# Graph attention over a 4096-node adjacency: ScalarE divides the rows, VectorE adds x and makes the table products that GpSimd made

## The chip, the cores and the metric

One core of one Trainium2 chip runs the kernel. The metric is the device time of one execution in microseconds (us); less is better. The profile is of one execution, and its span (first to last recorded instruction) is a little shorter than that execution's device time.

## The reference

x is 4096 x 128, adj is a 4096 x 4096 int32 matrix of zeros and ones. Cut to what matters:

```python
h = maximum(layernorm(x), 0)
H = h @ W_w.T + W_b
e = (H @ a_src)[:, None] + (H @ a_dst)[None, :] + a_b
e = where(adj == 0, -inf, e); e = where(e >= 0, e, 0.2 * e)
out = x + softmax(e, axis=1) @ H
```

Since exp(leaky(s+t)) is exp(s)exp(t) where s+t >= 0 and exp(0.2s)exp(0.2t) elsewhere, the kernel makes two tables of rows of H, one multiplied by exp(t) (B), one by exp(0.2t) (D), selects entries with 0/1 masks (edge and sign), and multiplies masks by tables on TensorE. Column 0 of H is a constant, so the row sum comes out of the same product. Each table is kept as an f16 high part and an f16 low part.

## The kernel before

**Staging.** Work is cut into 8 supersteps (`m`, also `ss`) of 512 destination rows. Each has 8 steps `c` over 512 source nodes. In a step TensorE does 32 matmuls of 258 columns (4 row groups `g` x 4 `k` x high mask and low mask, L993 and L995). All eight PSUM banks are accumulators. A flag chooses this fast path or a general one; the fast path runs here.

**What a step needs.** A half-tile of adjacency (1 MB of int32, loaded by two DMAs from SP and two from GpSimd's queue, ring of 4) is converted to one byte per entry by ScalarE (`bytes_of`, L417), transposed by VectorE (`turn`, L512) for the *next* superstep, and combined with sign bits into the masks. The sign bits of the 4 `k` are shared: ScalarE makes the first one or two (L375), VectorE the rest (L645); `ACT_SIGNS` and, in superstep 0, `BUILD_SIGNS` say how many ScalarE makes for even and odd `c`. Two VectorE instructions then make the low and the high mask (`masks_of`, L653 and L656). Masks lie in a ring of 4; `steps_used` tells ScalarE and VectorE that TensorE has done with a slot. A load into a ring slot is issued by SP (L269, issue at L243) and by GpSimd (L870, issue at L852) when `raw_converted` says that the slot was converted.

**The table build (superstep 0).** For each `c`, `products(c)` multiplies four tiles of H by the two columns of exponentials into a ring of `PRODS` = 3; VectorE makes `products(0)` (L662), GpSimd the other seven (L877, two instructions each, and between them the issue of the loads). ScalarE's `tables_hi(c)` (L397) rounds them to f16, VectorE's `tables_lo(c)` (L669) makes the low part and raises `D_ready`. TensorE's step `c` of superstep 0 waits for the masks, which VectorE makes after `tables_lo(c)` (step with `build=True`, L720 to L736).

**Between supersteps.** In step r = 9 (`EVICT`, counted from the superstep before) ScalarE (L430) and VectorE (L716) empty the eight banks, four pairs, and TensorE's next superstep waits for `banks_free` group by group. In step r = 6 (`DIVIDE`) VectorE adds the two halves (L741), takes the reciprocals of the row sums (L744), and multiplies each of the four groups by its reciprocal and by the scales `e_bc` (L748, four instructions of 128 elements). GpSimd's `residual(m)` (L887, four instructions) adds x and raises `res_ready`; SP's `store(m)` (L258) waits for that. GpSimd has these additions and its loads in one order written out by hand (L891 to L906). The last superstep has its own end (`finish`, L752) on VectorE, which the change leaves alone.

**Start.** ScalarE makes the signs of steps 0 and 1 (L380, L382), spreads, converts half-tile 5 and then makes the exponentials `BD_col` (L386, L387), which raise `BD_ready`; VectorE's `products(0)` waits for it.

## Time and profile before

| what | value |
|---|---|
| device time, median of 3 | 306.7 us (305.6 to 309.91) |
| the profiled execution's device time | 308.33 us |
| its span | 306.7 us |
| granted TensorE clock, mean over the span | 0.989 |
| PE busy | 265.8 us, 87% |
| VectorE (DVE) busy | 277.2 us, 90% |
| ScalarE (ACT) busy | 228.8 us, 75% |
| GpSimd (POOL) busy | 106.3 us, 35% |
| DMA moved | 71.64 MB |

The profiled execution took 1.6 us more than the median; its span and that median are the same number by chance. A busy share is a mean over stages: superstep 0 with the table build lies between about 50.6 and 92.6 us, supersteps 1 to 6 take about 30 us each, the last one ends at about 302 us, and `finish` and the last stores follow it.

### The profile page before, as it was taken

The numbers are of one execution on the slowest core, as the hardware profiler recorded it, in microseconds if no ns is written. First come the engines' busy times: TensorE is split into PE (matmuls) and PEld (weight loads), VectorE is DVE, ScalarE is ACT, GpSimd is POOL, SyncE is SP. The second block draws the span as 40 slices with busy tenths as digits, with TensorE's granted clock in tenths as the row PEclk, the third lists the DMA queues.
The fourth block names the chain that finished last, engine by engine and source line by source line (L and its number), as shares of the span: only waits on it lengthen the run. The fifth ranks groups of instructions, "written<-read, shape, count | busy, mean of one in ns | idle before, by whom it ended". The sixth has DMA issues, their size and how long they took to land. (4 is left out here: it accounts for less than half of the span.)

```text
span 306.7 us, 6888 instructions
## 1 busy us (share of the span) xinstructions
PE 265.8 (87%) x2230; PEld 225.0 (73%) x2230; DVE 277.2 (90%) x618; ACT 228.8 (75%) x243; POOL 106.3 (35%) x174
## 2 busy tenths in 40 slices
PE   0699684666898997999999999999999899999993
PEld 0688462555677875788888888877888788888883
DVE  2988689999999979999999999899999998999955
ACT  3098988986839788897989789787978898853311
POOL 0914143777304324133632363244333340110200
PEclk9999978999999999999999999999999999999999
DMA  7999999999985999999999999999999999010101
GB/s 214 237 290 290 289 291 276 222 286 225 235 184 127 267 304 307 291 240 305 311 304 239 316 308 296 259 305 300 288 264 319 304 298 243 1 34 2 32 6 37
DMA packets 23649, 71.64 MB, mean 234 GB/s; under 512 B 4945, under 2 KB 5329, under 8 KB 23633
## 3 DMA queue, kind: packets, MB, share of 16 engines
q1 hardware_dynamic: 12656, 36.78, 44.5%
q0 software_dynamic: 10240, 33.56, 40.3%
q10 hardware_dynamic: 736, 1.11, 1.3%
q8 instruction: 6, 0.10, 0.1%
q14 instruction: 11, 0.08, 0.1%
HBM read 69.34 MB, written 2.10 MB: 233 GB/s over the span
## 5 line engine op out<-in xcount | busy, mean ns | idle before, releaser
L993 PE MATMUL ps<-BD,hi_mask 128*128 128x258 f16 x992 | 224.5, 274 | 21.3 <-DVE hi_mask L656 13.3
L995 PE MATMUL ps<-BD,lo_mask 128*128 128x258 f16 x992 | 224.5, 275 | 0.0
L993 PEld LDWEIGHTS ps<-BD,hi_mask 128*128 128x128 fp8e4 x992 | 97.6, 98 | 41.0 <-issue 27.4
L417 ACT ACTIVATE adj<-raw 128x2048 fp8e4<-128x2048 int32 x56 | 105.7, 1900 | 15.1 <-DMA raw<-in_adj 13.6
L852 POOL DMA_DIRECT2D raw<-in_adj x120 | 68.5, 574 | 136.1 <-ACT adj L417 113.1
L995 PEld LDWEIGHTS ps<-BD,lo_mask 128*128 128x128 fp8e4 x992 | 97.0, 98 | 14.7
L375 ACT ACTIVATE lo_mask<-s_bc,H 128x512 int8 (+1 forms) x100 | 79.9, 856 | 9.9 <-PE ps L995 9.9
L645 DVE TENSOR_SCALAR lo_mask<-s_bc,nt_col 128x512 uint8 (+1 forms) x156 | 75.3, 547 | 0.6 <-issue 0.6
L653 DVE SCALAR_TENSOR_TENSOR lo_mask<-AT,lo_mask 128x512 uint32<-128x512 uint32 x64 | 48.3, 754 | 4.3 <-ACT lo_mask L375 3.4
L512 DVE STREAM_TRANSPOSE AT<-adj 128x256 uint32<-128x256 uint32 x128 | 48.5, 417 | 3.3 <-ACT adj L417 2.4
L656 DVE SCALAR_TENSOR_TENSOR hi_mask<-AT,lo_mask 128x512 uint32<-128x512 uint32 x64 | 49.3, 770 | 2.2
L887 POOL TENSOR_TENSOR res<-attn,x_sb 128x128 f32<-128x128 f32 x28 | 15.6, 585 | 32.1 <-DVE attn L748 17.3
L430 ACT ACTIVATE ga<-ps,AC_col 128x258 f32<-128x258 f32 x28 | 13.3, 474 | 17.9 <-PE ps L995 17.9
L877 POOL TENSOR_TENSOR xn<-H,BD_col 128x516 f32<-128x516 f32 x14 | 18.2, 1318 | 14.0 <-issue 8.8
L716 DVE SCALAR_TENSOR_TENSOR acc<-ps,AC_col,ga 128x258 f32<-128x258 f32 x28 | 11.7, 476 | 0.3 <-ACT ga L430 0.3
L397 ACT ACTIVATE BD<-xn 128x1032 f16<-128x1032 f32 x8 | 8.6, 1069 | 4.5 <-POOL xn L877 4.2
L524 DVE BATCH_NORM_STATS2 stats<-x_sb 128x6 f32<-128x128 f32 x32 | 6.9, 279 | 4.5 <-DMA x_sb<-in_x 4.5
L669 DVE TENSOR_TENSOR BD<-xn,BD 128x1032 f16<-128x1032 f32 x8 | 9.9, 1244 | 0.2 <-ACT BD L397 0.2
L953 PEld LDWEIGHTS ps<-w_aug,AT 128*128 128x128 f32 x64 | 8.0, 191 | 2.8 <-issue 1.4
L914 PE MATMUL ps<-small,Ws 128*128 128x128 f32 x1 | 0.4, 447 | 10.7 <-DVE bias_bc L551 10.7
L474 ACT ACTIVATE ga<-ps,AC_col 128x258 f32<-128x258 f32 x4 | 1.9, 477 | 10.2 <-PE ps L1011 10.2
L953 PE MATMUL ps<-w_aug,AT 128*128 128x130 f32 x64 | 8.6, 278 | 1.1 <-ACT AT L341 1.1
(102 smaller groups left out, 141.0 us busy)
## 6 DMA issues: line engine op xcount, KB each, us to landing
raw<-in_adj SPq DMA_DIRECT2D x120, 256.0 KB, 8.8
raw<-in_adj POOLq DMA_DIRECT2D x120, 256.0 KB, 9.9
BD<-in_adj SPq DMA_DIRECT2D x8, 256.0 KB, 21.8
BD<-in_adj POOLq DMA_DIRECT2D x8, 256.0 KB, 25.2
out<-res SPq DMA_DIRECT2D x28, 64.0 KB, 8.3
x_sb<-in_x ACTq DMA_DIRECT2D x8, 128.0 KB, 4.7
x_sb<-in_x SPq DMA_DIRECT2D x8, 128.0 KB, 4.8
out<-res SPq DMA_DIRECT2D x6, 32.0 KB, 1.6
```

The source lines that it names most:

```text
L375: last = nc.scalar.activation(signs[:, k], s_bc[:, bass.ds(ss * 512, 512)], ACT.Sign, bias=H[:, K * c + k, T_:T_ + 1])
L417: nc.scalar.activation(adj8[:, r % RING, :], raw[:, r % RING].rearrange("p s j -> p (s j)"), ACT.Sign, saturate=False).then_inc(raw_conver ...
L512: last = V.transpose(at_v[:, parity, r // 2, 2 * (r % 2) + i], adj8[:, r % RING, 1024 * i:1024 * i + 1024].bitcast(u32) .rearrange("p (c b ...
L645: last = V.tensor_scalar(signs[:, k], s_bc[:, bass.ds(ss * 512, 512)], nt_col[:, K * c + k:K * c + k + 1], ONE8, ALU.is_lt, ALU.mult)
L653: V.scalar_tensor_tensor(out=lo_mask[:, r % RING], in0=adjT, scalar=EDGE, in1=lo_mask[:, r % RING], op0=ALU.bitwise_and, op1=ALU.bitwise_a ...
L656: V.scalar_tensor_tensor(out=hi_mask[:, r % RING], in0=adjT, scalar=EDGE, in1=lo_mask[:, r % RING], op0=ALU.bitwise_and, op1=ALU.bitwise_x ...
L852: pool.dma_start(home[B * q:B * q + B, h % RING], adj_q[c, k, pair, q]).then_inc(landed[h % RING], 16)
L877: last = nc.gpsimd.tensor_tensor(prod[:, c % PRODS, part], H[:, K * c:K * c + K, 0:PAD], BD_col[:, part, K * c:K * c + K].unsqueeze(2).to_ ...
L887: nc.gpsimd.tensor_tensor(res[:, k, :], attn[:, k, :], x_sb[:, bass.ds(4 * m + k, 1), :].rearrange("p o f -> p (o f)"), ALU.add).then_inc( ...
L953: last = T.matmul(ps[:, 2 + i % 3, a * (F + 2):(a + 1) * (F + 2)], hT[:, P * t:P * t + P], w_aug[:], start=True, stop=True)
L993: T.matmul(ps[:, g, 0:2 * PAD], his[:, k, P * g:P * g + P], tables[:, K * c + k, 0], start=first, stop=final)
L995: last = T.matmul(ps[:, 4 + g, 0:2 * PAD], los[:, k, P * g:P * g + P], tables[:, K * c + k, 1], start=first, stop=final)
```

## The change

ScalarE gets a function `divide(m)` that multiplies the four groups by their reciprocals (four instructions, r = 6). VectorE's `divide(m)` ends after the reciprocals; a new `add_residual(m)` after step r = 7 multiplies all four groups by `e_bc` in one instruction of 128 x 512 and adds x in another. GpSimd's `residual` goes. `products(1)` to `products(7)` go from GpSimd to VectorE: 1 stands between the transposes of half-tiles 5 and 6, 2 ahead of step 1, 3 to 7 in the build steps 1 to 5. In the build, ScalarE makes three signs instead of two for odd `c`. GpSimd keeps its loads alone.

```diff
-    BUILD_SIGNS = (2, 2)
+    BUILD_SIGNS = (2, 3)
...
             def tables_hi(c):
-                if c == 0:
-                    act.wait_ge(prod_ready, 1)
-                else:
-                    act.wait_ge(prod_by_pool, c)
+                act.wait_ge(prod_ready, c + 1)
...
+                def divide(m):
+
+                    act.wait_ge(divisors_ready, m)
+                    act.wait_ge(res_ready, 4 * m)
+                    for k in range(K):
+                        nc.scalar.activation(attn[:, k, :], tot[:, k, 1:PAD], ACT.Copy,
+                                             scale=tot[:, k, PAD:PAD + 1]).then_inc(attn_ready, 1)
...
                 with act.Fori(1, C - 2) as m:
                     for r in range(LEAD, LEAD + 8):
                         step(m, r)
+                        if r == DIVIDE:
+                            divide(m)
...
-            def products():
+            def products(c):
                 for part in range(2):
-                    last = V.tensor_tensor(prod[:, 0, part], H[:, 0:K, 0:PAD],
-                                           BD_col[:, part, 0:K].unsqueeze(2).to_broadcast([P, K, PAD]), ALU.mult)
+                    last = V.tensor_tensor(prod[:, c % PRODS, part], H[:, K * c:K * c + K, 0:PAD],
+                                           BD_col[:, part, K * c:K * c + K].unsqueeze(2).to_broadcast([P, K, PAD]),
+                                           ALU.mult)
                 last.then_inc(prod_ready, 1)
...
             dve.wait_ge(BD_ready, 1)
-            products()
+            products(0)
             turn_first(5)
+            products(1)
             turn_first(6)
...
                     if build:
+                        if c + 2 < C:
+
+                            dve.wait_ge(D_ready, c)
+                            products(c + 2)
                         tables_lo(c)
...
                     V.reciprocal(tot[:, :, PAD], tot[:, :, 0]).then_inc(divisors_ready, 1)
-                    dve.wait_ge(divisors_ready, m + 1)
-                    dve.wait_ge(res_ready, 4 * m + 4)
-                    for k in range(K):
-                        V.scalar_tensor_tensor(out=attn[:, k, :], in0=tot[:, k, 1:PAD],
-                                               scalar=tot[:, k, PAD:PAD + 1], in1=e_bc[:],
-                                               op0=ALU.mult, op1=ALU.mult).then_inc(attn_ready, 1)
+
+                def add_residual(m):
+
+                    dve.wait_ge(attn_ready, 4 * m + 4)
+                    V.tensor_tensor(attn[:], attn[:], e_bc[:].unsqueeze(1).to_broadcast([P, K, F]),
+                                    ALU.mult).then_inc(scaled_rows, 1)
+                    dve.wait_ge(scaled_rows, m + 1)
+                    dve.wait_ge(res_stored, 64 * m + 64)
+                    V.tensor_tensor(res[:], attn[:], x_sb[:, bass.ds(4 * m, 4), :], ALU.add).then_inc(res_ready, 4)
...
                             step(m, odd, r)
+                            if r == DIVIDE + 1:
+                                add_residual(2 * pair + (1 - odd))
...
-                def products(c):
...
-                def residual(m):
...
                 pool.sem_inc(res_ready, 4)
-                pool.wait_ge(BD_ready, 1)
-                products(1)
-                products(2)
-                for c in range(PRODS, C):
-                    loads(0, EARLY + c - PRODS, EARLY + c - PRODS + 1)
-                    products(c)
-                loads(0, EARLY + C - PRODS, ADDED)
+                loads(0, EARLY, ADDED)
                 with pool.Fori(0, FULL) as m:
-                    residual(m)
                     loads(m, ADDED, ADDED + 8)
-                residual(FULL)
                 loads(FULL, ADDED, 8 * (C - FULL))
```

`divide` and `add_residual` are called at the same r in supersteps 6 and 7 too.

## Rows read from the trace of the kernel before

**Rows 1.** The page: busy shares, then the span in 40 slices, tenths busy (DMA).
```profile
PE 265.8 (87%) x2230; PEld 225.0 (73%) x2230; DVE 277.2 (90%) x618; ACT 228.8 (75%) x243; POOL 106.3 (35%) x174
...
DMA  7999999999985999999999999999999999010101
```
**Rows 2.** Windows, cut at supersteps: us; busy of PE, PEld, DVE, ACT, POOL; clock; DMA.
```profile
50.60:92.60 42.00, 31.49 (x256) 25.29 (x256) 40.88 (x60) 31.56 (x32) 21.68 (x26) 0.96 0.98 229
...
92.80:125.90 33.10, 29.42 (x256) 24.65 (x257) 29.89 (x65) 27.17 (x26) 11.38 (x22) 1.00 0.94 263
125.90:155.20 29.30, 29.29 (x262) 25.51 (x263) 28.73 (x64) 25.44 (x25) 11.51 (x20) 1.00 1.02 285
...
184.20:214.70 30.50, 29.11 (x256) 24.80 (x256) 28.53 (x63) 25.59 (x25) 11.85 (x20) 1.00 1.03 289
```
**Rows 3.** Timeline of PE: start, us, instruction, [idle before <-releaser].
```profile
69.61 0.27 PE L993 MATMUL ps<-BD,hi_mask 128*128 128x258 f16 x1 [1.91 <-DVE hi_mask L656]
...
117.17 0.27 PE L993 MATMUL ps<-BD,hi_mask 128*128 128x258 f16 x1 [1.52 <-DVE hi_mask L656]
121.55 0.27 PE L993 MATMUL ps<-BD,hi_mask 128*128 128x258 f16 x1 [0.63 <-DVE hi_mask L656]
125.91 0.27 PE L993 MATMUL ps<-BD,hi_mask 128*128 128x258 f16 x1 [0.63 <-DVE acc L716]
```
**Rows 4.** Groups of VectorE in 44 to 80 us: xcount | busy us, mean ns.
```profile
L656 DVE SCALAR_TENSOR_TENSOR hi_mask<-AT,lo_mask 128x512 uint32<-128x512 uint32 x6 | 8.7, 1456 | 0.2
...
L645 DVE TENSOR_SCALAR lo_mask<-s_bc,nt_col 128x512 uint8<-128x512 f32 x11 | 7.0, 682 | 0.6 <-issue 0.6
L653 DVE SCALAR_TENSOR_TENSOR lo_mask<-AT,lo_mask 128x512 uint32<-128x512 uint32 x6 | 6.1, 1024 | 0.2
...
L595 DVE TENSOR_SCALAR adj<-BD 128x2048 uint8<-128x2048 int32 x1 | 2.1, 2065 | 0.0
```
**Rows 5.** The same forms elsewhere: min/median/max ns (L653, L645), group (L595).
```profile
L653 DVE SCALAR_TENSOR_TENSOR lo_mask<-AT,lo_mask x64: 639/692/2680, 49.1 to 292.0; 128x512 uint32<-128x512 uint32 x64
...
L645 DVE TENSOR_SCALAR lo_mask<-s_bc,nt_col x23: 492/511/543, 224.7 to 257.2; 128x512 uint8<-128x512 f32 x23
...
L595 DVE TENSOR_SCALAR adj<-raw 128x2048 uint8<-128x2048 int32 x2 | 2.4, 1217 | 0.0
```
**Rows 6.** Timeline of VectorE: masks and products in the build, a gap.
```profile
40.97 1.30 DVE L662 TENSOR_TENSOR xn<-H,BD_col 128x516 f32<-128x516 f32 x2
...
43.78 0.77 DVE L512 STREAM_TRANSPOSE AT<-adj 128x256 uint32<-128x256 uint32 x2 [0.83 <-ACT adj L323]
...
53.23 2.68 DVE L653 SCALAR_TENSOR_TENSOR lo_mask<-AT,lo_mask 128x512 uint32<-128x512 uint32 x1
```
**Rows 7.** Timeline of POOL: products that lie over them, and a residual.
```profile
53.29 2.06 POOL L877 TENSOR_TENSOR xn<-H,BD_col 128x516 f32<-128x516 f32 x2
...
117.03 1.69 POOL L887 TENSOR_TENSOR res<-attn,x_sb 128x128 f32<-128x128 f32 x4
```
**Rows 8.** Timeline of VectorE: signs beside a residual, signs without, the division.
```profile
116.94 2.51 DVE L645 TENSOR_SCALAR lo_mask<-s_bc,nt_col 128x512 uint8 x2
...
202.00 1.14 DVE L748 SCALAR_TENSOR_TENSOR attn<-tot,e_bc 128x128 f32<-128x128 f32 x4
203.06 1.32 DVE L645 TENSOR_SCALAR lo_mask<-s_bc,nt_col 128x512 uint8 x3
...
206.24 0.91 DVE L645 TENSOR_SCALAR lo_mask<-s_bc,nt_col 128x512 uint8 x2
```
**Rows 9.** Groups of nearest forms: xcount | busy us, mean ns.
```profile
L741 DVE TENSOR_TENSOR tot<-acc 128x516 f32<-128x516 f32 x7 | 4.8, 688 | 0.0
...
L334 ACT ACTIVATE xn<-x_sb,shift,rstd 128x128 f32<-128x128 f32 x16 | 6.5, 481 | 0.0
```
**Rows 10.** Waits of ScalarE over the span: us in total, times, longest.
```profile
ACT ga L430 <- PE ps L995: 17.9, 26, 3.8
...
ACT adj L417 <- DMA raw<-in_adj: 13.6, 14, 2.3
```

More of the change, by code:

```diff
@@ L190, in graph_attention_kernel @@
         prod_ready = sem("prod_ready")
-        prod_by_pool = sem("prod_by_pool")
         tables_hi_ready = sem("tables_hi_ready")
@@ L211, in graph_attention_kernel @@
         attn_ready = sem("attn_ready")
+        scaled_rows = sem("scaled_rows")
         res_ready = sem("res_ready")
@@ L465, in _ @@
                         step(m, r)
+                        if r == DIVIDE:
+                            divide(m)
                 for r in range(LEAD, LEAD + 8):
                     step(C - 2, r, turn=r < 8)
+                    if r == DIVIDE:
+                        divide(C - 2)
                 for r in range(LEAD, 8):
                     step(C - 1, r, turn=False)
+                    if r == DIVIDE:
+                        divide(C - 1)
                 for k in range(K):
@@ L776, in _ @@
                 dve.wait_ge(AC_ready, 1)
+                products(2)
                 step(0, 0, 1, build=True, turned=False)
@@ L799, in _ @@
                         step(m, m % 2, r, turned=m < C - 2 or r < 8)
+                        if r == DIVIDE + 1:
+                            add_residual(m - 1)
                 for r in range(LEAD, 8):
@@ L803, in _ @@
                     step(C - 1, 1, r, turned=False)
+                    if r == DIVIDE + 1:
+                        add_residual(C - 2)
                 finish(C - 1)
@@ L870, in loads @@
                         load(r, m + r // 8, r % 8 // 2, r % 2)
-                def products(c):
-                    if c >= PRODS:
-                        pool.wait_ge(D_ready, c - PRODS + 1)
-                    for part in range(2):
-                        last = nc.gpsimd.tensor_tensor(
-                            prod[:, c % PRODS, part], H[:, K * c:K * c + K, 0:PAD],
-                            BD_col[:, part, K * c:K * c + K].unsqueeze(2).to_broadcast([P, K, PAD]), ALU.mult)
-                    last.then_inc(prod_by_pool, 1)
-                def residual(m):
-                    pool.wait_ge(res_stored, m * 64 + 64)
-                    for k in range(K):
-                        pool.wait_ge(attn_ready, 4 * m + (k + 1))
-                        nc.gpsimd.tensor_tensor(res[:, k, :], attn[:, k, :],
-                                                x_sb[:, bass.ds(4 * m + k, 1), :].rearrange("p o f -> p (o f)"),
-                                                ALU.add).then_inc(res_ready, 1)
-                pool.sem_inc(res_ready, 4)
-                pool.wait_ge(BD_ready, 1)
-                products(1)
-                products(2)
-                for c in range(PRODS, C):
-                    loads(0, EARLY + c - PRODS, EARLY + c - PRODS + 1)
-                    products(c)
-                loads(0, EARLY + C - PRODS, ADDED)
+                pool.sem_inc(res_ready, 4)
+                loads(0, EARLY, ADDED)
                 with pool.Fori(0, FULL) as m:
-                    residual(m)
                     loads(m, ADDED, ADDED + 8)
-                residual(FULL)
                 loads(FULL, ADDED, 8 * (C - FULL))
-                nc.gpsimd.drain()
-                for m in range(FULL + 1, C - 1):
-                    residual(m)
         @block.tensor
```

## The prediction

> **What bounds the kernel now.** I read the page first, then the windows cut at the supersteps, then the idle stretches of PE and what ended them, and last the timelines of VectorE, GpSimd and ScalarE around those stretches.
>
> The page [rows 1] shows VectorE at 90% and TensorE at 87%, with the DMA engines at nine tenths until nearly nine tenths of the span. Three resources are close to their limits, so the shares alone do not name the bound. The windows [rows 2] do. A superstep needs about 29 us of PE: PE is busy 29.29 of 29.30 us in the second one. The build superstep took 42.0 us with PE busy for 31.5 of them and VectorE for 40.9, so VectorE sets its length. The first superstep behind it took 33.1 us, 3.8 more than the next; a later one took 30.5. From there to the end PE is nearly never idle. Time can come back in two places only: where VectorE holds up the build, and where PE waits in the supersteps after it.
>
> PE's waits [rows 3] are of two kinds. Some end with the second mask: 1.91 us in the build (one of six rows of the kind there), 1.52 and 0.63 us at 117 and 121.5 us. Others end with VectorE's emptying of the first bank pair: 0.63 us at 125.91, and three more of about 0.6 us in later supersteps.
>
> What makes VectorE late is visible beside it. In the build the mask instruction of 0.69 us took 2.68 us [rows 5, 6] while GpSimd's products ran from 53.29 for 2.06 us [rows 7]. Later, two signs took 2.51 us where such a pair takes 0.91 us [rows 8], beside GpSimd's residual at 117.03 [rows 7]. So VectorE instructions that read two tensors, and signs, are held up while GpSimd reads and writes SBUF.
>
> **The build, step by step.** Relief from GpSimd: in 44 to 80 us the six L656 took 1456 ns on average, the six L653 1024 ns, eleven L645 682 ns and one L595 2065 ns [rows 4]. Undisturbed they take about 690, 692, 511 and 1217 ns [rows 5] (L656 is the same form as L653). That is 6 x 0.77 + 6 x 0.33 + 11 x 0.17 + 0.85 = 9.3 us of VectorE time given back.
>
> The Trainium skill ("SBUF — State Buffer", section "SBUF: two separate sides") says that VectorE and GpSimd take a shared port pair as an exclusive lock, and that the one that comes second "fully blocks". The trace agrees as far as 2.68 against 0.69 us goes. By the rule alone, every microsecond of GpSimd's products in the build could have cost VectorE one, which would be more than the 9.3 us counted here; the rows show only what I counted, so the sum keeps 9.3.
>
> Products moved in: seven pairs. The pair for c = 0 was recorded as 1.30 us with its overlap [rows 6] and holds VectorE for 1.22 us from its start to the next instruction's. 7 x 1.22 = 8.5 us. They all lie on VectorE, which is the path. One is partly free: `products(1)` stands where VectorE idled 0.83 us for a conversion by ScalarE [rows 6]. I take 0.8 us as given back. The product ring asks `products(c + 2)` to wait for `D_ready` of tables that VectorE itself made a step earlier, so that wait is over at once. `tables_hi(r + 1)` on ScalarE now follows a product that was made a whole VectorE step (about 5 us) before the low part needs it, against a ScalarE need of 1 us; that is hidden.
>
> Signs moved out: for c = 1, 3, 5, 7 VectorE makes one sign instead of two. Three cost 1.32 us and two 0.91 us [rows 8], so one is worth 0.41 us, four 1.6 us. ScalarE takes four more of about 0.7 us each. From c = 3 on it has room, being busy 31.6 of 42 us in the build [rows 2]. The one for c = 1 does not: it stands before the exponentials `BD_col` (L386), and VectorE's first product starts at 40.97 [rows 6], directly when they are ready. That costs 0.7 us.
>
> Build sum: 9.3 + 0.8 + 1.6 - 8.5 - 0.7 = 2.5 us saved. Bounds: if the products run like a pair of L741 without overlap (2 x 0.69, 9.7 us in all) and the gap is not filled, 0.5 us; if the seven pairs cost 7.5 us because they overlap better with their neighbours, and the late exponentials hide behind the half-tile that arrives anyway, 4.3 us.
>
> **The division and x, per superstep.** VectorE loses the four L748, which hold it 1.06 us from 202.00 to 203.06 [rows 8], and gains two instructions of 128 x 512. The nearest row is L741 with 516 elements, 688 ns [rows 9]; two make 1.4 us. Net 0.3 us more. In exchange it is no longer held up by `residual`: 1.60 us at 116.94 [rows 8], and between 0.75 and 1.8 us at each of the six other places, 7.7 us in all seven. So VectorE is 0.8 us lighter in each superstep, and, what matters more, the masks of steps 6 and 7 come 1.1 and then up to 2.7 us earlier, since x is added after them.
>
> ScalarE takes four instructions of 128 x 128 from SBUF to SBUF. The nearest row is L334: 16 of them, 6.5 us busy, 0.41 us each [rows 9], so 1.6 us per superstep. Its busy time goes from 25.5 to 27.1 us in about 29.5 [rows 2]. What hides it are ScalarE's own waits: 13.6 us for arriving half-tiles and 17.9 us for PE's groups [rows 10], some 4 us per superstep, one of the first kind mostly directly behind the place of `divide`. Queued behind `divide` on ScalarE are the conversion of half-tile 7, the signs of step 7 and then the emptying of the banks; VectorE's transpose and mask wait for these. Without that cover it would cost the full 1.6 us in each of seven supersteps. The reciprocals are ready before ScalarE gets there (VectorE makes them ahead of its step 6, at which ScalarE is ahead of it), so its new wait is short. GpSimd's queue only loses work: its loads no longer stand behind products or residuals. SP's `store` waits for `res_ready`, now raised after VectorE's step 7, about 2 us later than before, but its next load is not due until the conversion behind `EVICT`, some 7 us later; nothing is late there.
>
> What it is worth on PE: in superstep 1, the wait of 1.52 us falls to about 0.45 (mask 1.06 us earlier) and that of 0.63 us goes [rows 3]: 1.7 us. The waits of 0.6 us at the banks, four of them, end with VectorE's arrival there; if it comes 0.8 us earlier they would go, 2.5 us in all, but by then ScalarE and the half-tiles may be the later ones. I count half, 1.2 us. Bounds for this part: a loss of 1 us, if ScalarE is late in a few supersteps, up to a gain of 5 us, if all of PE's waits after 100 us (some 6 us) but one go.
>
> **Sum.** 2.5 + 1.7 + 1.2 = 5.4 us. The profiled execution has a span of 306.7 and a device time of 308.33 us, 1.6 outside the span, so such an execution would take 302.9. It was 1.6 us over the median of the runs shown; against the median of 306.7 the forecast is 301.3 us.
>
> **Rivals.**
>
> *The half-tiles or ScalarE take the later gain.* The DMA engines are busy at 1.02 or more in every window after the first superstep [rows 2], that is, a superstep of 29.3 to 30.5 us also is what its 8 MB take. What PE saves after 93 us then comes back as waits for conversions. For it: the busy DMA row and ScalarE's 13.6 us of waits for arrivals. Against it: PE begins the last superstep some 12 us after the last half-tile has come, so there is a lead to eat. Then only the build's 2.5 us and a little stay: 303 to 306 us. Chance 0.27.
>
> The Trainium skill ("SBUF — State Buffer", section on the bandwidth-pool intuition) gives about 358 GB/s from HBM to one core. At that figure the loads, as an estimate, would leave more room than this rival allows; the engines' busy share here speaks for less room, and I keep to it.
>
> *All of VectorE's relief arrives.* PE runs without gaps from 93 us, and the build saves its upper bound: 4.3 + 5 us, so 296 to 299 us. For it: VectorE is the last releaser of all of PE's waits in [rows 3]. Against it: ScalarE at 27.1 of 29 us leaves little to spare. Chance 0.12.
>
> *ScalarE becomes the bound (slower).* If its 1.6 us are not absorbed, every superstep ends that much later: 306.7 - 2.5 + 7 x 1.6 = 315 us. It decides once ScalarE's idle time per superstep, now about 4 us, falls below the jitter of the arrivals. In the window from 155 us ScalarE went into the emptying of the banks without any wait once, which speaks for it; that it still had 4 us of idle time in that superstep, and that its lateness there is made up between the four groups, where it waits 0.4 us three times, speaks against it. Chance 0.04; another 0.07 for a weaker form that gives back everything, 306 to 312 us.
>
> **How the numbers follow.** Forecast as summed, 299 to 303 us: 0.50. The others as given. A difference of 2%, 6.1 us, is about what a measurement of this kernel can tell from no change. Faster by more (under 300.6 us) needs the second rival or the lower half of the forecast's own range: 0.12 + 0.25 = 0.37. Slower by more: 0.04. Within: 0.59. The range from 297 to 306 us leaves out a part of the second rival and the slower cases, about 0.17 together.
>
> **What would show it.** In the profile after: no L653 or L656 above 0.9 us between 44 and 80 us; the first step's masks ready near 56 us rather than 59; PE's first wait for a bank near 90 us instead of 92.8; the new products at about 0.69 us each; the two wide instructions at about 0.69 each; ScalarE's division at 0.4 each with waits for arrivals in `bytes_of` no larger than now; PE without a wait over 1 us between 100 and 125 us. The forecast is wrong if VectorE then waits for L375 or L417 over 1 us per superstep, if the last half-tile still arrives at 261 us with PE waiting before it, or if the build steps are set by `tables_hi`.

## The result and the profile after

| | before | changed |
|---|---|---|
| device time, median of 20 runs each | 307.83 us (305.32 to 312.07) | 304.29 us (302.19 to 307.85) |
| ratio, 95% interval | | 0.9895 (0.9868 to 0.9921) |
| profiled execution, device time | 308.33 us | 305.16 us |
| its span | 306.7 us | 303.5 us |
| VectorE busy | 277.2 us | 267.9 us |
| ScalarE busy | 228.8 us | 238.2 us |
| GpSimd busy | 106.3 us | 71.9 us |

The change makes the kernel 1.0% faster by the ratio, some 3.2 us, clear of its interval and under the 2% that counts as a difference here. The ratio leaves out the few executions of either kernel that took over 1.5% longer than its fastest. The forecast of 301.3 us asked for 5.4 us; 304.29 us lies outside the 299 to 303 us that the sum was given. Where the two traces part is best seen at the places where TensorE waits for its banks. The first fence is the timeline of PE in the changed kernel (L990 is L993 of before), the second the windows cut at the supersteps, columns as in [rows 2].

```profile
66.79 0.27 PE L990 MATMUL ps<-BD,hi_mask 128*128 128x258 f16 x1 [1.77 <-DVE hi_mask L667]
...
89.11 0.27 PE L990 MATMUL ps<-BD,hi_mask 128*128 128x258 f16 x1 [0.78 <-DVE acc L729]
96.77 0.27 PE L990 MATMUL ps<-BD,hi_mask 128*128 128x258 f16 x1 [0.35 <-DVE hi_mask L667]
...
121.27 0.27 PE L990 MATMUL ps<-BD,hi_mask 128*128 128x258 f16 x1 [1.75 <-DVE acc L729]
...
150.93 0.27 PE L990 MATMUL ps<-BD,hi_mask 128*128 128x258 f16 x1 [0.88 <-DVE acc L729]
...
241.43 0.27 PE L990 MATMUL ps<-BD,hi_mask 128*128 128x258 f16 x1 [2.00 <-DVE acc L729]
```
```profile
89.10:121.30 32.20, 29.29 (x257) 24.76 (x258) 28.63 (x63) 29.14 (x30) 9.72 (x18) 1.00 0.95 261
121.30:150.90 29.60, 28.75 (x256) 24.88 (x256) 27.56 (x61) 25.59 (x29) 9.30 (x16) 1.00 1.03 294
150.90:180.90 30.00, 28.84 (x257) 25.02 (x258) 27.75 (x61) 26.78 (x29) 9.30 (x16) 1.00 1.04 278
...
210.60:241.40 30.80, 28.79 (x256) 24.89 (x257) 27.77 (x61) 27.33 (x29) 9.25 (x16) 1.00 1.04 284
```

TensorE's first wait for a bank ends at 89.11 us; before it ended at 92.80. So 3.7 us are won by the end of the build superstep. Superstep 1 takes 32.2 us instead of 33.1 [rows 2], another 0.9. Then the lead shrinks: the bank at 125.91 [rows 3] is now reached at 121.27 (4.6 us earlier), but the one at 244.49 us only at 241.43, 3.1 us earlier. The masks of steps 6 and 7 of superstep 1 no longer hold TensorE up; the waits of 1.52 and 0.63 us in [rows 3] are gone. In their place every bank is waited for: 1.75, 0.88, 1.13, 1.01 and 2.00 us, where before four of these five waits lay between 0.57 and 0.63 us and the fifth did not occur.

VectorE in the build, groups of 44 to 80 us (xcount | busy us, mean ns):

```profile
L673 DVE TENSOR_TENSOR xn<-H,BD_col 128x516 f32<-128x516 f32 x14 | 8.9, 678 | 0.5 <-issue 0.5
...
L664 DVE SCALAR_TENSOR_TENSOR lo_mask<-AT,lo_mask 128x512 uint32<-128x512 uint32 x7 | 4.8, 692 | 0.2
L656 DVE TENSOR_SCALAR lo_mask<-s_bc,nt_col 128x512 uint8<-128x512 f32 x9 | 4.2, 505 | 0.0
L667 DVE SCALAR_TENSOR_TENSOR hi_mask<-AT,lo_mask 128x512 uint32<-128x512 uint32 x6 | 4.2, 692 | 0.2
L606 DVE TENSOR_SCALAR adj<-BD 128x2048 uint8<-128x2048 int32 x1 | 1.2, 1216 | 0.0
```

Against [rows 4] the high mask fell from 1456 to 692 ns, the low one from 1024 to 692, the signs from 682 to 505, the conversion from 2065 to 1216: the undisturbed durations of [rows 5].

ScalarE's waits over the span, then the stretch of superstep 5 in which VectorE falls behind:

```profile
ACT adj L414 <- DMA raw<-in_adj: 13.1, 10, 2.4
```
```profile
222.61 1.91 ACT L414 ACTIVATE adj<-raw 128x2048 fp8e4<-128x2048 int32 x1 [2.17 <-DMA raw<-in_adj]
224.43 1.57 ACT L375 ACTIVATE lo_mask<-s_bc,H 128x512 int8 x2
...
228.81 1.25 ACT L435 ACTIVATE attn<-tot 128x128 f32<-128x128 f32 x4
```
```profile
224.55 0.77 DVE L523 STREAM_TRANSPOSE AT<-adj 128x256 uint32<-128x256 uint32 x2 [0.84 <-ACT adj L414]
226.10 0.69 DVE L664 SCALAR_TENSOR_TENSOR lo_mask<-AT,lo_mask 128x512 uint32<-128x512 uint32 x1 [0.78 <-ACT lo_mask L375]
...
235.45 0.69 DVE L766 TENSOR_TENSOR attn<-attn,e_bc 128x512 f32<-128x512 f32 x1
236.22 0.69 DVE L770 TENSOR_TENSOR res<-attn,x_sb 128x512 f32<-128x512 f32 x1
```

A half-tile comes 2.17 us late for ScalarE. It belongs to the *next* superstep, but VectorE transposes it ahead of this step's masks, and ScalarE converts it ahead of this step's signs. So VectorE loses 0.84 and 0.78 us at once; at 232.56 and 234.11 us it loses 0.24 and 0.78 more, and TensorE's wait of 2.00 us for the next bank follows. ScalarE's waits for arrivals are as large as before (13.1 against 13.6 us, [rows 10]). VectorE's waits for ScalarE, for a converted half-tile and for signs, have grown. Over the span, first before, then changed (us in total, times, longest):

```profile
DVE lo_mask L653 <- ACT lo_mask L375: 3.4, 7, 0.8
DVE AT L512 <- ACT adj L417: 2.4, 3, 1.3
```
```profile
DVE lo_mask L664 <- ACT lo_mask L375: 7.5, 13, 0.8
DVE AT L523 <- ACT adj L414: 4.0, 7, 1.2
```

In supersteps 2 to 5 alone these two waits are 2.3 us before (125.3 to 243.9 us) and 7.5 us in the changed kernel (120.6 to 240.8 us).

### The profile page after: what moved, and what is told of

Its sections match the earlier page's. It is cut to its first block and busy times, and to the rows that moved or that the text cites. A ratio compares the mean times of both kernels' runs of the same rounds, so it can differ in the third digit from the quotient of the medians.

```text
span 303.5 us, 6844 instructions
## 1 busy us (share of the span) xinstructions
PE 263.1 (87%) x2230; PEld 223.7 (74%) x2230; DVE 267.9 (88%) x614; ACT 238.2 (78%) x275; POOL 71.9 (24%) x132
## 5 line engine op out<-in xcount | busy, mean ns | idle before, releaser
L990 PE MATMUL ps<-BD,hi_mask 128*128 128x258 f16 x992 | 225.1, 274 | 18.7 <-DVE acc L729 7.5
L990 PEld LDWEIGHTS ps<-BD,hi_mask 128*128 128x128 fp8e4 x992 | 97.9, 99 | 37.2 <-issue 23.2
L414 ACT ACTIVATE adj<-raw 128x2048 fp8e4<-128x2048 int32 x56 | 105.6, 1899 | 14.1 <-DMA raw<-in_adj 13.1
L879 POOL DMA_DIRECT2D raw<-in_adj x120 | 67.5, 565 | 176.4 <-ACT adj L414 154.4
L375 ACT ACTIVATE lo_mask<-s_bc,H 128x512 int8 (+1 forms) x104 | 82.3, 854 | 5.6 <-PE ps L992 5.6
L656 DVE TENSOR_SCALAR lo_mask<-s_bc,nt_col 128x512 uint8 (+1 forms) x152 | 68.0, 510 | 0.0
L664 DVE SCALAR_TENSOR_TENSOR lo_mask<-AT,lo_mask 128x512 uint32<-128x512 uint32 x64 | 43.0, 672 | 8.1 <-ACT lo_mask L375 7.5
L667 DVE SCALAR_TENSOR_TENSOR hi_mask<-AT,lo_mask 128x512 uint32<-128x512 uint32 x64 | 44.3, 692 | 2.2
L673 DVE TENSOR_TENSOR xn<-H,BD_col 128x516 f32<-128x516 f32 x16 | 10.2, 680 | 1.2 <-ACT BD_col L387 0.7
L925 PE MATMUL ps<-AT,w_src_bc 128*128 128x512 f32 x16 | 8.2, 615 | 3.1 <-ACT s_bc L346 1.7
L435 ACT ACTIVATE attn<-tot 128x128 f32<-128x128 f32 x28 | 8.8, 384 | 1.5 <-DVE tot L761 1.5
L681 DVE TENSOR_TENSOR BD<-xn,BD 128x1032 f16<-128x1032 f32 x8 | 9.7, 1212 | 0.0
```

The costliest lines, as they stand in the source:

```text
L375: last = nc.scalar.activation(signs[:, k], s_bc[:, bass.ds(ss * 512, 512)], ACT.Sign, bias=H[:, K * c + k, T_:T_ + 1])
L414: nc.scalar.activation(adj8[:, r % RING, :], raw[:, r % RING].rearrange("p s j -> p (s j)"), ACT.Sign, saturate=False).then_inc(raw_conver ...
L656: last = V.tensor_scalar(signs[:, k], s_bc[:, bass.ds(ss * 512, 512)], nt_col[:, K * c + k:K * c + k + 1], ONE8, ALU.is_lt, ALU.mult)
L664: V.scalar_tensor_tensor(out=lo_mask[:, r % RING], in0=adjT, scalar=EDGE, in1=lo_mask[:, r % RING], op0=ALU.bitwise_and, op1=ALU.bitwise_a ...
L667: V.scalar_tensor_tensor(out=hi_mask[:, r % RING], in0=adjT, scalar=EDGE, in1=lo_mask[:, r % RING], op0=ALU.bitwise_and, op1=ALU.bitwise_x ...
L673: last = V.tensor_tensor(prod[:, c % PRODS, part], H[:, K * c:K * c + K, 0:PAD], BD_col[:, part, K * c:K * c + K].unsqueeze(2).to_broadcas ...
```

## The experiments

The first four runs tested the reading that the build gained and the new division gave time back at the banks.

**products_only**: the kernel before with the products and signs of the change alone; `divide` and `residual` stay as they were.

```diff
 # on the kernel before
-    BUILD_SIGNS = (2, 2)
+    BUILD_SIGNS = (2, 3)
+            products(c)          # all eight on VectorE, placed as in the change
-                products(c)      # on GpSimd
```

> The kernel before with only the table products moved to VectorE (and the third sign on ScalarE for odd steps of the build); the division and GpSimd's addition of x stay as they were. Theory A (the build gained, and the new division gives some of it back at the banks): TensorE's first wait for a bank comes 3.7 us earlier than in the kernel before (near 89.1 us), the waits at the later banks stay near 0.6 us, and the whole gain is kept: 3.5 to 4.5 us, ratio 0.986 to 0.989, as good as the full change or better. Rival B (the half-tiles' arrival sets the pace behind the build, whatever the engines do): the first bank is as early, but supersteps 1 to 5 stretch until the last half-tile arrives as late as before, and less than 2 us stay, ratio 0.994 or more. Rival C (the two parts add, each with its share): about 2.5 us, ratio 0.992.

Measured: ratio 0.9890 (0.9849 to 0.9931); repeated beside `vector_again`, 0.9853 (0.9804 to 0.9902). In its trace TensorE's first bank wait ends at 88.32 us. This is the full change's gain, by the products alone. Theory A's first half stands. Rival C's 0.992 lies just inside the first interval, and outside the repeated one. Rival B as worded here, 0.994 or more with the last half-tile as late as before, fell: the conversion of the last half-tile starts at 256.65 us instead of 261.87.

**division_only**: the full change without its products and its third sign.

```diff
 # on the changed kernel
-    BUILD_SIGNS = (2, 3)
+    BUILD_SIGNS = (2, 2)
-            products(1) ... products(7)   # on VectorE
+                products(c)               # on GpSimd, between its loads, as before
```

> The full change without its products: GpSimd makes the table products as before and ScalarE two signs for odd steps; ScalarE divides and VectorE scales and adds x. Theory A (the division is what gives time back): superstep 1 is about 1 us shorter, supersteps 2 to 5 about 0.4 us longer each, with TensorE waiting 0.9 to 2 us at each bank behind VectorE; in sum 0 to 1 us slower than before, ratio 1.000 to 1.004. Rival C (the parts add, each a gain): 1 to 2 us faster, ratio 0.994 to 0.997. Rival B (arrival of half-tiles sets the pace): ratio 1.000, and no wait at the banks over 0.7 us.

Measured: ratio 0.9952 (0.9922 to 0.9983). The division alone gains about 1.5 us. Theory A's second half, that it gives time back, falls, and so does rival B's 1.000; the ratio is rival C's. Its trace does show theory A's wait at some banks (1.96 us at 124.48, 1.30 us at 212.99), and still the kernel is faster. The parts don't seem to add: 0.989 times 0.995 would be 0.984, and the full change has 0.9895. With the first measurement of the products the intervals still touch; with the repeated one (0.9853) they part.

**add_later**: VectorE scales and adds x behind the emptying of the banks.

```diff
-    ADDED, STORED = AHEAD + 2, AHEAD + 3
+    ADDED, STORED = AHEAD + 2, AHEAD + 5
-                            if r == DIVIDE + 1:
+                            if r == EVICT + 1:
                                 add_residual(...)
```

> The full change, but VectorE scales and adds x after step 10 (behind the emptying of the banks) instead of after step 7, and SP stores two loads later. Theory A (the two wide instructions stand between the masks and the emptying of the banks, on which TensorE waits): VectorE reaches the banks about 1.4 to 1.7 us earlier, TensorE's waits there fall from 0.9, 1.1, 1.0 and 2.0 us to 0.3 or less in supersteps 2 to 5, and the time falls by 2 to 4 us against the full change, ratio to the kernel before 0.977 to 0.983. Rival B (arrival of half-tiles): the supersteps stay at 29.7 to 30.8 us, the wait moves elsewhere, ratio 0.988 to 0.991.

Measured: ratio 0.9896 (0.9831 to 0.9960), as the full change. The 2 to 4 us of theory A did not come; a smaller effect of the place would not show in so wide an interval. Its trace is of an execution of 308.93 us, over 3 us above the other three, so nothing is read from it.

**vector_divides**: ScalarE has no part in the division.

```diff
-                    # ScalarE: divide(m), four activations
+                    # VectorE, in divide(m):
+                    for k in range(K):
+                        V.scalar_tensor_tensor(out=attn[:, k, :], in0=tot[:, k, 1:PAD],
+                                               scalar=tot[:, k, PAD:PAD + 1], in1=e_bc[:],
+                                               op0=ALU.mult, op1=ALU.mult).then_inc(attn_ready, 1)
```

> The full change without ScalarE's part: VectorE divides and scales in four instructions at step 6 as before, and adds x in one wide instruction after step 7; ScalarE has nothing of it. Theory D (ScalarE's 1.25 us per superstep delays the signs of step 7, for which VectorE waits 0.25 to 0.8 us, and costs 0.25 us between the wide instructions): these waits go, VectorE has 0.35 us more work, the banks are emptied some 0.3 us earlier, 1 to 2 us in all, ratio 0.984 to 0.987. Theory A alone (place of the additions decides): the wide instruction between step 7 and the banks is half as long, 0.7 us earlier, against 1.06 us more at step 6: no change, ratio 0.988 to 0.991. Rival B: no change either.

Measured: 0.9844 (0.9761 to 0.9927), too wide to tell. The same kernel again in five rounds:

> The kernel of vector_divides again, for a narrower interval beside products_again. If only the start of superstep 1 counts and arrivals set the rest, it ends where the full change ends, 0.988 to 0.991; if taking the division off ScalarE is worth something, 0.982 to 0.986.

> The kernel of products_only again, beside vector_again: 0.988 to 0.991 if the division's own gain (0.995 alone) is lost once the products are moved, because the half-tiles then arrive too late; 0.993 if the first measurement was luck.

Measured: `vector_again` 0.9892 (0.9855 to 0.9930), `products_again` 0.9853 (0.9804 to 0.9902). `products_again` lies below both values that were expected for it. The intervals overlap each other and the full change's. Which engine divides makes no difference that these runs resolve.

What all these traces have in common showed when they were put in one table: the start of VectorE's emptying of the banks in superstep 0 and in superstep 5, and the time between.

| kernel | superstep 0 | superstep 5 | between |
|---|---|---|---|
| before | 92.17 | 243.87 | 151.7 |
| full change | 88.49 | 240.81 | 152.3 |
| products_only | 87.70 | 239.41 | 151.7 |
| products_again | 88.26 | 239.12 | 150.9 |
| division_only | 91.20 | 241.84 | 150.6 |
| vector_divides | 89.07 | 241.29 | 152.2 |
| vector_again | 87.82 | 238.29 | 150.5 |

These five supersteps take about 151.5 us whoever divides and whether GpSimd disturbs or not. In `products_twice` (below) they begin 10.0 us later than in products_only and take 152.3 us as well. Something else sets their pace. The supply of half-tiles was the candidate, in the form that it stretches each superstep and not that it fixes the time of the last arrival. The next runs went for it.

**light_before, light_after, light_products**: three kernels in which, from half-tile 12 on, only half of each half-tile is loaded.

```diff
 # in loads() of SP and of GpSimd
-                        load(r, m + r // 8, r % 8 // 2, r % 2)
+                        for q in SP_PART:          # POOL_PART on GpSimd
+                            sp.dma_start(raw[B * q:B * q + B, r % RING, 0],
+                                         adj_q[m + r // 8, r % 8 // 2, r % 2, q][:, 0]
+                                         ).then_inc(raw_in[r % RING], 16)
```

> The kernel before, but from half-tile 12 on SP and GpSimd load only the first half of each half-tile (the rest of the buffer keeps old bytes, so the result is not the reference's; every conversion, mask and matmul is as before). The bytes of supersteps 2 to 7 are halved. Rival B (arrival of half-tiles sets the pace between the first bank and the sixth, 151.7 us from the first emptying of a bank in superstep 0 to that in superstep 5): ScalarE's waits for arrivals go, these five supersteps take 29.1 to 29.6 us each, 145 to 148 us, and the time falls by 4 to 6 us, ratio 0.980 to 0.987. Theory E (the engines themselves set it, VectorE with GpSimd's interference at its side): 150 us or more, ratio 0.993 or more.

> The full change with the same halved loads from half-tile 12 on (result not the reference's). Rival B: with the arrivals out of the way the division's relief of VectorE shows: 145 us or less for the five supersteps, banks waited for 0.5 us or less, 5 to 8 us below the full change, ratio 0.962 to 0.973, and the distance to the other halved kernel is 5 us instead of 3.3. Theory E: the banks still wait 0.9 to 2 us, ratio 0.985 to 0.989.

> products_only with the loads halved from half-tile 12 on, as in light_before and light_after (result not the reference's). It tells what of the distance between those two (301.33 and 297.62 us) is the products and what the division. Theory K (the division takes VectorE's delay out of superstep 1, about 1 us, and nothing later, since TensorE sets the pace at 28.7 us there): superstep 1 takes 30.9 us as in light_before against 29.8 in light_after, the rest is equal, 298.3 to 299.2 us, ratio 0.970 to 0.974. Rival L (the division is worth nothing even then): as light_after, 297.6 us, ratio 0.968.

Measured: 301.33 us, ratio 0.9800 (0.9744 to 0.9856) for before; 297.62 us, 0.9686 (0.9633 to 0.9739) for the change; 298.73 us, 0.9741 (0.9673 to 0.9810) for the products alone. ScalarE has no wait for arrivals left behind the build in these traces, and the five supersteps of the table take 146.1, 144.9 and 146.2 us. Windows by superstep, first light_before, then light_after, then light_products:

```profile
91.80:122.70 30.90, 28.95 (x257) 24.81 (x258) 29.71 (x65) 26.09 (x24) 11.40 (x22) 1.00 0.54 162
122.70:151.50 28.80, 28.78 (x258) 24.89 (x256) 27.77 (x63) 24.96 (x24) 11.10 (x20) 1.00 0.52 155
...
209.10:237.80 28.70, 28.62 (x257) 24.95 (x256) 27.91 (x63) 24.98 (x24) 11.14 (x20) 1.00 0.53 156
```
```profile
89.30:119.10 29.80, 28.93 (x257) 24.87 (x258) 28.31 (x63) 27.76 (x29) 9.67 (x18) 1.00 0.55 168
119.10:147.80 28.70, 28.70 (x257) 25.07 (x258) 27.71 (x61) 25.93 (x28) 9.05 (x16) 1.00 0.53 156
...
205.30:234.00 28.70, 28.70 (x258) 24.95 (x256) 27.44 (x61) 26.30 (x29) 9.12 (x16) 1.00 0.54 156
```
```profile
88.30:120.00 31.70, 29.65 (x263) 25.43 (x264) 30.43 (x66) 26.47 (x25) 11.14 (x22) 1.00 0.53 158
120.00:149.00 29.00, 28.80 (x259) 24.91 (x257) 28.04 (x63) 25.33 (x26) 11.12 (x20) 1.00 0.53 154
```

With the supply out of the way the supersteps 2 to 5 take 28.8 us on average in all three, PE busy nearly throughout. The waits of 0.9 to 2 us at the banks, which theory A gave to the division, are gone with nothing of the division changed; 0.52 us is left at one of them. In supersteps 2 to 5 VectorE waits 1.2 us for ScalarE's signs in each of the three, with the division on ScalarE and without, and no longer for a conversion. What remains between light_before and light_after is 3.7 us, not the 5 expected: the build and about 1 us in superstep 1. In light_products that 1 us is missing (the window of 31.7 us is cut too late; between the starts of VectorE's emptying the superstep takes 31.0 us, against 29.8 in light_after and 30.9 in light_before; the medians, 298.73 and 297.62, lie 1.1 us apart), so theory K holds and rival L does not: the division's relief is worth 1 us in superstep 1, and nothing later even without a shortage, since TensorE is then the limit.

**lighter_after**: three quarters of the bytes; GpSimd's loads halved, SP's whole.

> The full change with GpSimd's two loads of each half-tile halved and SP's whole from half-tile 12 on, three quarters of the bytes (result not the reference's). If the rate of supply sets the pace of supersteps 2 to 5 (29.4 to 30.8 us with all bytes), three quarters of it need about 22.5 us at the same rate, less than TensorE's 28.7: ScalarE's waits for arrivals are gone and the time is that of light_after, 297 to 298.5 us, ratio 0.966 to 0.970. If it is the delay of the single transfer, the supersteps fall only part of the way, to 29.2 us or more, and the time is 299.5 us or more.

Measured: 297.27 us, ratio 0.9694 (0.9626 to 0.9762), the same as with half the bytes. Its windows:

```profile
119.10:147.80 28.70, 28.70 (x259) 25.08 (x257) 27.37 (x60) 25.70 (x29) 8.98 (x16) 1.00 0.98 228
...
205.30:234.00 28.70, 28.66 (x257) 24.83 (x255) 27.61 (x60) 26.36 (x30) 9.07 (x16) 1.00 0.99 228
```

The DMA engines are busy at 0.97 to 1.00 here as well and ScalarE waits for nothing of theirs. So that busy share does not say that supply is short; ScalarE's waits for arrivals do. The run does not separate rate from delay as it was meant to: SP's loads, whole as before, landed in 6.9 us (median) instead of 9.2, so with fewer bytes both were better.

**one_queue**: SP issues all loads from half-tile 12 on.

```diff
-                        load(r, m + r // 8, r % 8 // 2, r % 2)      # SP: two of the four DMAs
+                        for q in QUADRANTS:                         # SP: all four; GpSimd: none
+                            sp.dma_start(raw[B * q:B * q + B, r % RING], adj_q[m + r // 8, r % 8 // 2, r % 2, q]
+                                         ).then_inc(raw_in[r % RING], 16)
```

> The full change, but from half-tile 12 on SP issues all four loads of a half-tile and GpSimd none. Theory I (the DMA engines move some 300 GB/s while SP's and GpSimd's queues serve the same half-tile and some 230 GB/s for the 6 us in which they do not, behind each store): the rate stays near 300, ScalarE's waits for arrivals fall from 13 to under 6 us, supersteps 2 to 5 come to 29.2 us, ratio to the kernel before 0.975 to 0.982. Rival J (the rate does not depend on the queues, or one queue carries less): the supersteps stay at 30 us or grow, ratio 0.989 or more.

Measured: 328.02 us median of four. Three took 327.97 to 328.56 us and one 311.70, so no ratio stands here; all four are above the slowest of the twenty executions of the full change (307.85). The trace is of the one of 328.56 us, and what follows holds for it alone; the granted clock is 1.00 in the windows shown. Windows, then ScalarE's waits:

```profile
120.60:155.30 34.70, 29.43 (x256) 24.67 (x256) 28.23 (x61) 26.71 (x29) 0.00 (x0) 1.00 1.04 251
155.30:190.20 34.90, 29.43 (x256) 24.67 (x256) 28.19 (x61) 26.54 (x29) 0.00 (x0) 1.00 1.04 250
```
```profile
ACT adj L416 <- DMA raw<-in_adj: 43.3, 37, 2.5
```

Theory I fell: the rate was not steadier at 300 but lower, 250 GB/s, against 289 in the full change (the mean from 121 to 240 us). The supersteps stretched to 34.8 us, and ScalarE's waits for arrivals grew from 13.1 to 43.3 us. The two rates times the two lengths give the same 8.7 MB, but they must, since the rate is the bytes of a window over its length; it is the waits that say the loads were late. The edit changes three things at once: one issuing engine instead of two, one kind of queue for all loads, and SP's stores in the way of all of them. Which of these costs the time was not tried.

**first_hole, convert_first**: two attempts to get loads out earlier, on the full change. ScalarE converts the half-tile of step 9 ahead of the banks, once in superstep 0 or in every superstep.

```diff
                     if r == EVICT:
+                        if first and turn:
+                            bytes_of(m, r - lag)
                         evict(m)
-                        if turn:
+                        if turn and not first:
                             bytes_of(m, r - lag)
```

> The full change, but in superstep 0 ScalarE converts half-tile 8 of the second round ahead of the emptying of the banks instead of behind it, so that the next load is issued about 5 us earlier; the DMA engines stood idle for some 4 us there. Rival B (total supply: every idle microsecond of the DMA engines is lost): superstep 1 is 3 to 4 us shorter, the rest unchanged, ratio to the kernel before 0.976 to 0.981. Theory F (latency: what counts is the delay from each superstep's first conversion behind the banks to its data, four half-tiles later): superstep 1 shorter by 1 to 2 us, ratio 0.983 to 0.987. Theory E: 0.989.

> The same in every superstep: ScalarE converts the half-tile of step 9 ahead of the emptying of the banks, so each time the load that follows is issued some 3 us earlier. Theory F (latency): ScalarE's wait of 2 to 2.4 us for the half-tile of step 5 goes, supersteps 2 to 5 fall from 30.0 to 29.2 us or less, ratio 0.972 to 0.979. Rival B (total supply): no gain beyond that of the first superstep, 0.976 to 0.981, with the waits moved to later steps. If ScalarE is then late at the banks instead, the waits there grow over 2 us and the ratio is 0.985 or more.

Measured: first_hole 0.9908 (0.9844 to 0.9973), convert_first 311.76 us median of four (305.74 to 321.93), ratio 0.9992 (0.9895 to 1.0090). The four executions of convert_first took 305.74, 308.36, 315.16 and 321.93 us; its trace is of the first. In first_hole, filling the 4 us in which the DMA engines stood idle shortened superstep 1 by 1 us, and no gain in the whole can be told from 0.9908: the 3 to 4 us of rival B in its strict form did not come. In convert_first superstep 1 took 29.1 us instead of 32.2, supersteps 2 to 5 together 121.2 instead of 120.2 us and superstep 6 31.9 instead of 28.4: what was won in front was lost behind. ScalarE's waits for arrivals grew from 13.1 to 21.2 us, so theory F's gain did not come either. Why the later waits grow is open.

```profile
ACT adj L414 <- DMA raw<-in_adj: 21.2, 18, 3.5
```

**products_twice**: products_only, and GpSimd makes the seven pairs once more into a tile nobody reads.

```diff
 # on products_only, GpSimd, between the loads as before
+                    for part in range(2):
+                        nc.gpsimd.tensor_tensor(
+                            spare, H[:, K * c:K * c + K, 0:PAD],
+                            BD_col[:, part, K * c:K * c + K].unsqueeze(2).to_broadcast([P, K, PAD]), ALU.mult)
```

> The kernel of products_only, with GpSimd multiplying the same seven pairs once more into a spare tile that nobody reads, between its loads as in the kernel before; the result is unchanged. It puts GpSimd's interference back without taking VectorE's products away. Theory G (in the build VectorE lost 9.3 us to GpSimd and pays 8.5 us for the products): VectorE's mask and sign instructions grow to 1 to 3 us again, the first bank is waited for 7 to 10 us later than in products_only, near 96 to 98 us, ratio to the kernel before 1.010 to 1.020. Rival H (the loads that stood between GpSimd's products were the cost, not the interference): the masks stay under 0.9 us, the first bank stays near 89 us, ratio 0.988 to 0.992.

Measured: 314.76 us, ratio 1.0172 (1.0086 to 1.0257). Groups of 44 to 88 us, and PE's first wait for a bank:

```profile
L661 DVE TENSOR_TENSOR xn<-H,BD_col 128x516 f32<-128x516 f32 x14 | 11.1, 833 | 0.5 <-issue 0.5
...
L655 DVE SCALAR_TENSOR_TENSOR hi_mask<-AT,lo_mask 128x512 uint32<-128x512 uint32 x6 | 7.3, 1214 | 0.2
L644 DVE TENSOR_SCALAR lo_mask<-s_bc,nt_col 128x512 uint8<-128x512 f32 x9 | 7.0, 814 | 0.0
```
```profile
98.34 0.27 PE L1000 MATMUL ps<-BD,hi_mask 128*128 128x258 f16 x1 [0.78 <-DVE acc L717]
```

The bank comes 10.0 us later than in products_only (98.34 against 88.32), and VectorE's instructions grow again: high masks to 1214 ns, signs to 814, the products to 833 from 677 (the low masks stay at 692). Theory G holds, rival H does not: it is GpSimd's arithmetic that costs VectorE the time. The 10.0 us are not the 9.3 of the kernel before once more: some 2.2 us of them are VectorE's own products (14 x 0.16), which GpSimd made before.

## Why the prediction was right and wrong

**The build: right in its mechanism, 1 us too small.** The term of relief, 9.3 us, came out instruction by instruction, and products_twice shows the interference coming back with GpSimd's products. The products cost a little less than was counted, 1.17 to 1.22 us a pair from start to start. The sum said 2.5 us and the trace has 3.7. The late exponentials cost the 0.7 us of the sum (VectorE idles 0.72 us before its first product, at 41.48 instead of 40.97), of which 0.26 is hidden because the front of this execution ran that much ahead. From the first product to the first bank VectorE took 51.20 us before and 47.01 now, 4.2 us less, where the sum has 3.2. Left out were 0.3 us of the low parts (1244 to 1212 ns, eight of them) and 0.3 us of idle time (1.1 us went, 0.8 was counted); the pairs give another 0.2. The rest is not attributed. The size also depends on the execution: the first bank comes at 91.79 to 92.80 us in three traces with GpSimd's products (before, division_only, light_before) and at 88.31 to 89.69 in ten without them (all but those of add_later, one_queue and products_twice), 3.4 us earlier on average; the medians of light_before and light_products lie 2.6 us apart. In the row that the forecast leaned on, the mask of 2.68 us starts at 53.23 us, 0.06 ahead of GpSimd's product: that the one that comes second is held up, the rows do not show.

**Superstep 1: right mechanism, too large.** The waits of 1.52 and 0.63 us went, as forecast. But 1.7 us were counted where the trace has 0.9 and the kernels with halved loads 1.1. The step that failed is adding a wait removed as time won. TensorE came to the end of the superstep 2.1 us earlier, counted from its start (30.4 us instead of 32.5), but VectorE's next duty in the same superstep, the banks, came only 1.0 us earlier (its emptying starts 32.15 us after that of superstep 0 instead of 33.12), and the wait of 0.63 us there became 1.75 us. Such a wait is won only as far as the chain behind it moves too. The forecast's sign that it is right, no wait over 1 us between 100 and 125 us, did not come.

**Supersteps 2 to 6: wrong.** The term of 1.2 us for the banks was to come from VectorE arriving 0.8 us earlier. It came out as a loss of 1.6 us in the two traces; scatter may be all of that, since one kernel shows 150.5 and 152.2 us in the table above (vector_again, vector_divides). The safe reading is: nothing was won. VectorE's work did get lighter, but it waited 7.5 us for ScalarE in supersteps 2 to 5 where it had waited 2.3. That is 1.9 us per superstep, over the 1 us that the forecast named as a sign of being wrong. The forecast saw the reason, as its first rival, and gave it 0.27. It was set aside because TensorE starts its last superstep some 12 us after the last half-tile, "a lead to eat". That step failed: PE's lead over the last arrival did not cover the late half-tiles before it. The likely reason is the order of work. In each step VectorE's queue holds the transpose of a half-tile of the next superstep *ahead* of this superstep's masks, and ScalarE's holds its conversion ahead of the signs. A late half-tile delays masks that do not need it. This order is in the code and the stretch at 222 us shows it at work; another order was not tried. That late half-tiles are what holds these supersteps is shown: 28.8 us per superstep, no waits for arrivals and only short waits of VectorE for ScalarE's signs with half or three quarters of the bytes, 29.7 us (before) and 30.0 us (changed) and these waits with all. Whether it is the rate of supply or the delay of the single load stays open.

**ScalarE's part: right in size, its cover not fully shown.** The four instructions take 1.25 us (1.6 counted), and taking them off ScalarE again changes nothing that can be resolved in the time. The slower rival stayed out. But VectorE's waits for ScalarE in supersteps 2 to 5 are, with all the bytes, 7.5 and 4.9 us in the change and in division_only and 3.2, 3.7, 3.8 and 6.0 us where VectorE divides (products_only, products_again, vector_again, vector_divides). With halved loads they are 1.2 us either way. So a part of the growth may be the division, behind a late half-tile; the runs do not separate it.

**The bound for the whole.** Products 0.989 or 0.985 and division 0.995, alone; 0.9895 together. The median of 304.29 us lies in the range given for the first rival, 303 to 306 us (0.27), not in that of the sum, 299 to 303 us (0.50). The rival's reason, late half-tiles, is the one that the runs bear out, though its 2.5 us for the build was 1 us short. The chance of no difference over 2%, 0.59, was the largest, and that is what came, with the sign that the forecast had. That the total was not further off is in part luck: the build gave 1.2 us more than its term, and superstep 1 and the banks together some 3.6 less than theirs in the two traces.

The Trainium skill ("DMA: Bandwidth & Descriptors", section "Issuing engines are not separate DMA queues") says that issuing from several engines saves only the time to issue. Here all four executions with one issuing engine took 311.70 us or more and all twenty with two 307.85 or less, and the one trace with one engine has 250 GB/s where the change has 289. So on this kernel more than the time to issue hangs on the edit; whether it is the number of issuing engines, the kind of queue or the order of loads and stores on SP, the runs do not show.

## What to carry to other kernels

When VectorE is the path and GpSimd computes beside it, count GpSimd's instruction at VectorE's loss and not at zero: here seven pairs of products cost VectorE some 8.4 us to make itself and 9.3 us, in lengthened instructions, to let GpSimd make. Before adding up waits that a lighter engine removes, look for waits on arrivals in the repeating stage; where they are there, run it once with fewer bytes, and if they go and the stage shortens, expect little from lighter engines in it. A lead in transfers may not help where something urgent stands behind the transfer's consumer in an engine's queue.

## What the runs showed of the hardware

- Two f32 products of 128 x 516 on GpSimd beside VectorE's masks stretch these from 0.69 to as much as 2.68 us (low mask) and 3.09 us (high mask, at 55.94 us in the kernel before). The transposes are not affected: two pairs took 0.76 and 0.77 us, as elsewhere, while GpSimd's products ran from 42.17 to 47.22 us, and none of the 128 took over 452 ns.
- The same loads moved at 250 GB/s in the one trace in which SP issues all (an execution of 328.56 us; another took 311.70) and at 289 GB/s in that of the change, where SP and GpSimd issue half each. Why is open: the runs do not tell the number of queues from their kind or their order.
- The DMA busy share was 1.02 to 1.04 at 278 to 298 GB/s with all the bytes (supersteps 2 to 5), 1.04 at 250 GB/s in `one_queue`, and 0.97 to 1.00 at 222 to 228 GB/s with three quarters of the bytes, where ScalarE waited for no arrival behind the build. The share is no measure of room.
- Converting ahead of the banks (`convert_first`) gave 305.74, 308.36, 315.16 and 321.93 us. Four executions are few, and the spread is not explained.
